# Mamba output projection in four quarters instead of two halves

## The edit

Each of the four items of the next image now makes two groups of four output matmuls (256 columns of the bank) and one 128x256 addition. The two groups stand at slots 8 and 10, the addition at slot 13; in the last item (15) the groups stand together at slot 2 and the addition at slot 4, ahead of the last image's early groups. Semaphore counts follow: `out_mm` and `res_added` count quarters for the first three images and halves for the last.

```diff
-PE_OUT = {8: (0,), 10: (1, 2), 11: (3,)}
+PE_OUT = {8: (0,), 10: (1,)}
+PE_LAST_OUT = 2
+DVE_LAST_OUT = 4
...
-        def image_output(k):
-            half = k % ITEMS_PER_IMAGE
-            return half if k >= ITEMS_PER_IMAGE and half < 2 else None
         def outputs_before(k):
-            return 2 * (k // ITEMS_PER_IMAGE - 1) + k % ITEMS_PER_IMAGE
+            return max(k - ITEMS_PER_IMAGE, 0)
...
-            def add_output(b, part, bank_, late=0):
-                wait(dve, out_mm, 2 * (b + late) + part + 1)
+            def add_output(k):
+                b, quarter = k // ITEMS_PER_IMAGE - 1, k % ITEMS_PER_IMAGE
+                wait(dve, out_mm, outputs_before(k + 1))
+                if quarter == 0:
+                    dve.wait_ge(load_res[b], 16)
+                dst = res[b][:, quarter * CHUNK // 2:(quarter + 1) * CHUNK // 2]
+                dve.tensor_tensor(dst, dst, work[0][:, 0:CHUNK // 2], ALU.add).then_inc(res_added, 1)
+            def add_last(part, late):
+                wait(dve, out_mm, outputs_before(ITEMS) + 2 * late + part + 1)
                 if part == 0:
-                    dve.wait_ge(load_res[b], 16)
-                dst = res_half(2 * b + part)
-                dve.tensor_tensor(dst, dst, bank_, ALU.add).then_inc(res_added, 1)
+                    dve.wait_ge(load_res[NB - 1], 16)
+                dst = res_half(2 * (NB - 1) + part)
+                dve.tensor_tensor(dst, dst, work[part], ALU.add).then_inc(res_added, 1)
...
-                    if s == DVE_OUT and image_output(k) is not None:
-                        add_output(k // ITEMS_PER_IMAGE - 1, image_output(k), work[0])
+                    if k >= ITEMS_PER_IMAGE and s == (DVE_LAST_OUT if k == ITEMS - 1 else DVE_OUT):
+                        add_output(k)
...
-                    if k >= 2 and image_output(k - 2) is not None:
-                        wait(pe, res_added, outputs_before(k - 2) + 1)
+                    wait(pe, res_added, outputs_before(k - 1))
...
+            def output_piece(k, i):
+                if i == 0 and k < ITEMS - 1:
+                    wait(pe, dt_ready, HALVES * (k + 1) + 1)
+                mm = project_out(k // ITEMS_PER_IMAGE - 1, 2 * (k % ITEMS_PER_IMAGE) + i,
+                                 work[0][:, 128 * i:128 * i + 128])
+                if i == 1:
+                    mm.then_inc(out_mm, 1)
+            def early_piece(r):
+                if r == 0:
+                    wait(pe, res_added, outputs_before(ITEMS))
+                mm = project_out(NB - 1, r, work[r // 4][:, 128 * (r % 4):128 * (r % 4) + 128], range(1))
+                if r % 4 == 3:
+                    mm.then_inc(out_mm, 1)
...
-                    if image_output(k) is not None:
-                        for r in PE_OUT.get(s, ()):
-                            if r == 0:
-                                wait(pe, dt_ready, HALVES * (k + 1) + 1)
-                            project_out(k // ITEMS_PER_IMAGE - 1, 4 * image_output(k) + r, work[0])
+                    if ITEMS_PER_IMAGE <= k < ITEMS - 1:
+                        for i in PE_OUT.get(s, ()):
+                            output_piece(k, i)
+                    if k == ITEMS - 1 and s == PE_LAST_OUT:
+                        output_piece(k, 0)
+                        output_piece(k, 1)
```

More of the change, by code:

```diff
@@ L912, in post @@
                 if b >= 2:
-                    wait(dve, out_mm, 2 * (b - 1))
+                    wait(dve, out_mm, ITEMS_PER_IMAGE * (b - 1))
                 rows = slice(j * CHUNK // 8, (j + 1) * CHUNK // 8)
@@ L919, in post @@
                                       ALU.mult).then_inc(gated, 1)
-            def add_output(b, part, bank_, late=0):
-                wait(dve, out_mm, 2 * (b + late) + part + 1)
+            def add_output(k):
[7 more added lines that the diff above has]
+                wait(dve, out_mm, outputs_before(ITEMS) + 2 * late + part + 1)
                 if part == 0:
-                    dve.wait_ge(load_res[b], 16)
-                dst = res_half(2 * b + part)
-                dve.tensor_tensor(dst, dst, bank_, ALU.add).then_inc(res_added, 1)
+                    dve.wait_ge(load_res[NB - 1], 16)
+                dst = res_half(2 * (NB - 1) + part)
+                dve.tensor_tensor(dst, dst, work[part], ALU.add).then_inc(res_added, 1)
             def statistics(layer, n):
                 if layer == 0:
-                    dve.wait_ge(res_added, n // 2 * 2 + 2 if n < TILES - 2 else n + 3)
+                    dve.wait_ge(res_added, 2 * n + 2 if n < TILES - 2 else outputs_before(ITEMS) + n - TILES + 5)
                     src = res_half(n)
@@ L951, in _ @@
                         times_c(n)
-                    if s == DVE_OUT and image_output(k) is not None:
-                        add_output(k // ITEMS_PER_IMAGE - 1, image_output(k), work[0])
+                    if k >= ITEMS_PER_IMAGE and s == (DVE_LAST_OUT if k == ITEMS - 1 else DVE_OUT):
+                        add_output(k)
                     if k == ITEMS - 1 and s in AT_EARLY_ADD:
-                        add_output(NB - 1, AT_EARLY_ADD.index(s), work[AT_EARLY_ADD.index(s)])
+                        add_last(AT_EARLY_ADD.index(s), 0)
                     if k == ITEMS - 1 and 0 <= s - AT_STATS < TILES - 2:
@@ L959, in _ @@
             for part in range(2):
-                add_output(NB - 1, part, work[part], 1)
+                add_last(part, 1)
                 statistics(0, TILES - 2 + part)
@@ L1175, in project_out @@
             def project_out(b, r, place, mambas=range(MAMBAS)):
-                q = r % 4
                 wait(pe, gated, HALVES * (ITEMS_PER_IMAGE * b + ITEMS_PER_IMAGE - MAMBAS + mambas[-1] + 1))
@@ L1180, in project_out @@
                 for g in sources:
-                    mm = pe.matmul(place[:, 128 * q:128 * q + 128],
-                                   y_gated[b % 2][:, g, r // 2, :, r % 2], w_out[g // 2][:, g % 2, :],
+                    mm = pe.matmul(place, y_gated[b % 2][:, g, r // 2, :, r % 2], w_out[g // 2][:, g % 2, :],
                                    start=(g == sources[0]), stop=(g == sources[-1]), skip_group_check=True)
-                if q == 3:
+                return mm
+            def output_piece(k, i):
[10 more added lines that the diff above has]
+                if r % 4 == 3:
                     mm.then_inc(out_mm, 1)
@@ L1230, in _ @@
                             transposes(g)
-                    if image_output(k) is not None:
-                        for r in PE_OUT.get(s, ()):
-                            if r == 0:
-                                wait(pe, dt_ready, HALVES * (k + 1) + 1)
-                            project_out(k // ITEMS_PER_IMAGE - 1, 4 * image_output(k) + r, work[0])
+                    if ITEMS_PER_IMAGE <= k < ITEMS - 1:
[4 more added lines that the diff above has]
+                        output_piece(k, 1)
                     if k == ITEMS - 1 and s in AT_EARLY_OUT:
                         for r in range(2):
-                            early = 2 * AT_EARLY_OUT.index(s) + r
-                            project_out(NB - 1, early, work[early // 4], range(1))
+                            early_piece(2 * AT_EARLY_OUT.index(s) + r)
                     if k == 0:
@@ L1246, in _ @@
                 sum_states(n)
-            wait(pe, res_added, 2 * (NB - 1) + 2)
+            wait(pe, res_added, outputs_before(ITEMS) + 2)
             for h in range(HALVES):
```

## The computation

```python
def _mamba(x, W_in, conv_w, conv_b, W_x, W_dt, b_dt, A_log, D_skip, W_out):
    xz = einsum('bld,ed->ble', x, W_in);  xc, z = split(xz, 2)
    xc = silu(causal_conv(xc, conv_w) + conv_b)
    dbc = einsum('ble,re->blr', xc, W_x)
    dt = softplus(einsum('blr,er->ble', dbc[..., :8], W_dt) + b_dt)
    Bm, Cm = dbc[..., 8:24], dbc[..., 24:];  A = -exp(A_log)
    # for each step: h = exp(dt*A) * h + dt*x*B ;  y = sum over 16 states of h*C
    y = (ys + xc * D_skip) * silu(z)
    return einsum('ble,de->bld', y, W_out)

b, c, h, w = x.shape                                  # 4, 128, 32, 32, float32
x = mamba1(x.reshape(b*h, w, c)) + mamba2(x.reshape(b*w, h, c)) + x     # shapes restored
out = relu(batch_norm(x, gamma0, beta0));  shortcut = x
out = conv3x3(out, onebit(w0));  out = relu(batch_norm(out, gamma1, beta1))
out = conv3x3(out, onebit(w1)) + shortcut
```

## The kernel as it stood

| what | value |
|---|---|
| measured time, median of 3 runs | 848.93 us (847.19 to 849.27) |
| span of the profiled execution (its own device time is not given apart from this) | 847.5 us |
| PE busy | 764.2 us (90%) |
| DVE busy | 750.4 us (89%) |
| ACT busy | 727.1 us (86%) |
| POOL busy | 713.4 us (84%) |
| product with C on DVE, 128x1024 | 1224 ns each, 95 times |
| addition of an output half, 128x512 | 678 ns each (median), 10 times |
| output matmul before the last group, 128x128 by 128 | 281 ns (median), 224 times |

### Profiler output for the unedited kernel

The page is one execution under the profiler, slowest core; times in us unless marked ns, Lnnn a source line. Parts: engine busy times, 40 slices in busy tenths (PEclk is TensorE's granted clock), DMA queues, the critical chain, the costliest instruction groups (busy, mean ns, idle before and its releaser), DMA issues.

```text
span 847.5 us, 13089 instructions
## 1 busy us (share of the span) xinstructions
PE 764.2 (90%) x4510; PEld 386.1 (46%) x4510; DVE 750.4 (89%) x476; ACT 727.1 (86%) x1301; POOL 713.4 (84%) x337
## 2 busy tenths in 40 slices
PE   8788989999999999898999998989999987678998
PEld 5534434343435453434353533434444433337876
DVE  2798999999999999999999999999999999984241
ACT  4889999999999999999999999999999999545050
POOL 0658999999999999999999999999999999980000
PEclk9799989999999999999999999999999999799999
DMA  7808071544335251527070717262534436000001
GB/s 201 299 4 272 26 250 52 184 143 158 144 113 189 84 210 57 229 67 260 29 271 28 251 51 251 76 223 79 195 108 145 159 101 224 2 1 1 1 37 63
DMA packets 39146, 110.97 MB, mean 131 GB/s; under 512 B 7244, under 2 KB 9384, under 8 KB 39080
## 3 DMA queue, kind: packets, MB, share of 16 engines
q1 hardware_dynamic: 37724, 109.84, 37.2%
q10 hardware_dynamic: 1356, 0.29, 0.2%
HBM read 106.97 MB, written 3.15 MB: 130 GB/s over the span
## 4 chain that ended last, share of the span: by engine, by line
DVE 27%; POOL 21%; PE 19%; issue 18%; ACT 12%; SPq 2%; DMA 1%; DVEq 0%; POOLq 0%; ACTq 0%
DVE state L894 13%; POOL state L598 10%; DVE bank L894 10%; POOL state L589 10%; PE bank L1283 8%; PE bank L1089 4%; ACT bank L694 3%; PE bank L1082 3%; ACT product L718 3%; ACT state L705 2%; DVE state L904 2%; POOL u L612 1%; ACT L753 1%; ACT dt L758 1%; SPq L406 1%
## 5 line engine op out<-in xcount | busy, mean ns | idle before, releaser
L598 POOL TENSOR_TENSOR state<-state,wide 128x1024 f32<-128x1024 f32 x161 | 378.1, 2368 | 10.0 <-DVE state L894 10.0
L589 POOL TENSOR_TENSOR state<-u,wide 128x1024 f32<-128x1024 f32 x128 | 301.7, 2369 | 11.9 <-PE bank L1089 11.7
L1089 PE MATMUL bank<-state,ident 64*64 64x512 f32 x2048 | 264.1, 627 | 0.5 <-POOL state L598 0.3
L894 DVE TENSOR_TENSOR_SCAN state<-state,bank 128x1024 f32<-128x1024 f32 x95 | 214.9, 2272 | 2.8 <-PE bank L1082 2.8
L718 ACT ACTIVATE product<-u_tok,b_tok 128x256 f32<-128x256 f32 x512 | 213.0, 499 | 2.3 <-PE bank L1082 1.8
L1082 PE MATMUL bank<-ident,product 128*128 128x128 f32 x1024 | 143.4, 285 | 67.9 <-ACT product L718 32.4
L1082 PEld LDWEIGHTS bank<-ident,product 128*128 128x128 f32 x1024 | 115.7, 146 | 164.2 <-issue 95.9
L694 ACT ACTIVATE bank<-dt,a_neg 128x512 f32<-128x512 f32 x256 | 166.0, 680 | 25.5 <-DVE state L894 16.8
L705 ACT ACTIVATE state<-dt,a_neg 128x512 f32<-128x512 f32 x256 | 167.0, 715 | 0.6 <-PE bank L1089 0.6
L894 DVE TENSOR_TENSOR_SCAN state<-bank,state 128x1024 f32<-128x1024 f32 x66 | 149.9, 2270 | 0.8 <-ACT bank L694 0.8
L894 DVE TENSOR_TENSOR_SCAN bank<-bank,state 128x1024 f32<-128x1024 f32 x62 | 141.6, 2284 | 3.8 <-ACT bank L694 2.9
(11 more groups left out here) (101 smaller groups left out, 509.3 us busy)
## 6 DMA issues: line engine op xcount, KB each, us to landing
wide<-bc_rows SPq DMA_DIRECT2D x176, 512.0 KB, 6.2
wide<-bc_rows SPq DMA_DIRECT2D x32, 256.0 KB, 3.5
x_t<-in_x_dram SPq DMA_DIRECT2D x4, 512.0 KB, 4.8
out_dram<-x_t SPq DMA_DIRECT2D x8, 256.0 KB, 2.0
k_room<-in_L_conv_w_dram SPq DMA_DIRECT2D x2, 576.0 KB, 4.7
bc_rows<-dbc SPq DMA_DIRECT2D x16, 64.0 KB, 1.6
state<-in_L_conv_W_in_dram SPq DMA_DIRECT2D x2, 256.0 KB, 3.9
x_tok<-in_x_dram ACTq DMA_DIRECT2D x1, 256.0 KB, 3.7
```

The costliest lines, as they stand in the source:

```text
L589: pool.tensor_tensor(tile(n), u[:, :, :], over_halves(b_wide[:, PLAIN.index(s), :]), ALU.mult).then_inc(plain_input, 1)
L598: pool.tensor_tensor(tile(n), tile(n), over_halves(c_wide[:, n % NST, :]), ALU.mult).then_inc(output_pool, 1)
L894: dve.tensor_tensor_scan(flat(target), flat(decay), flat(source), 0.0, ALU.mult, ALU.add).then_inc(scanned, 1)
L1089: return pe.matmul(y_sum[64 * h:64 * h + 64, b, :], weights[rows, :], source[rows, h, :], start=first, stop=last)
```

## Expected

The VectorE was taken to set the pace, GpSimd close behind; additions cancel, the first item's wait and up to 0.64 us in the last item are won, 0.27 us lost: about 1 us less, 848.0 us, between 846.2 and 849.5 us.

## On the chip

The edit hardly moved the run time (-0.26%).

| | before | the change |
|---|---|---|
| device time, median of 20 runs | 847.84 us (845.89 to 849.63) | 845.57 us (843.43 to 849.31) |
| ratio to before | 1 | 0.9974, 95% interval 0.9964 to 0.9983 |
| profiled execution, span | 847.5 us | 844.8 us |
| profiled execution, device time | not given | 846.57 us |
| DVE, PE, POOL busy | 750.4, 764.2, 713.4 us | 750.1, 766.3, 713.0 us |

The kernel became 2.3 us faster, a change of 0.26% that is clear of its interval. The page shows nearly the same busy times; what differs is found in the timelines.

The account below looks back on a forecast made before the run.

Parts of the forecast that it names:

- The additions were forecast to cost the same in quarters as in halves: VectorE, items with output: twelve quarter additions at 0.27 us and six halves at 0.54 us both make 3.24 us.
- the first output item's wait of 0.43 us: VectorE's wait for TensorE's transposes, late behind sixteen output matmuls; removing it was to win some 0.4 to 0.5 us.
- the tenths that GpSimd might have hidden: Items where GpSimd is equally tight and hides part of a quarter addition: perhaps some tenths of a us won.
- the twelfth quarter: One more addition on the VectorE in the last item, set against the gain at 0.27 us.
- up to the 0.64 us: Last item: gain of at most the 0.64 us that the VectorE waits there for output matmuls.
- TensorE, kept busier by the quarter's matmuls, resumes faster: Last item: TensorE may resume faster than after its long idle; eight transposes took 1.94 us there, 1.27 after a shorter one.
- The strongest way to the other side: Last item's matmuls and output's wait in six more items delay transposes or sums, some 0.4 us each: 851.5 us; slower 0.06.

## Afterwards

### Why the prediction was wrong

The forecast was 848.0 us, about 1 us below the 848.93 us then known, in a range of 846.2 to 849.5 us; the change measured 845.57 us, below the range, against 847.84 us. Half of the miss of 2.4 us is the reference: over 20 runs the kernel before is 1.1 us faster than over the first three. The other half is the change's gain, 2.3 us instead of 0.9 us.

In what follows an item is timed from the VectorE's gating in it to the gating in the next, and "the last item" is the stretch behind the gating in item 15. In it the VectorE waits for TensorE three times: at two early additions of the last image's output, and at the last gating.

**Items 4 to 14: right in the main.** The additions were forecast to cost the same in quarters as in halves, 12 x 0.27 = 6 x 0.54 = 3.24 us, with the first output item's wait of 0.43 us won besides and perhaps some tenths more. Each item with a quarter takes 44.47 us, 0.27 us more than the 44.20 us without, so the tenths that GpSimd might have hidden did not show. Items 4 to 14 became 0.69 us shorter together (490.11 to 489.42 us): 0.54 us in the first output item, and 0.27 us because the twelfth quarter stands in the last item; item 14 of the change, at 44.75 us, took back 0.28 us, and small differences make up the rest. The forecast set 0.27 us for that twelfth quarter against the gain once more, though it was already among the twelve.

The forecast laid the first item's wait to sixteen output matmuls alone. It took a low clock as well: TensorE's granted clock was 0.66 from 246 to 251 us in the trace before. In two other kernels with the same sixteen matmuls there, the clock was 1.00 in that stretch and the item took 44.73 us, without the wait. In the first trace of the change the clock was 0.66 too, and with eight matmuls there was no wait.

**The last item: the term that failed.** The prediction allowed it "up to the 0.64 us" that the VectorE waits at the first early addition. In the two traces the last item was 2.37 us shorter (41.76 to 39.39 us). The sum left out the waits behind the first: 2.52 us at the second early addition and 1.84 us at the last gating, which became 0.87 and 1.21 us. It took durations read from one trace as properties of the order of work. They are properties of TensorE's clock in that execution: behind an idle time of 3.07 us the same sixteen matmuls took 3.52 us in one trace and 1.95 us in the other. Nor does it hold that TensorE, kept busier by the quarter's matmuls, resumes faster: the eight transposes behind them took 1.06 us in one trace of the change and 1.94 us in another, as much as in the trace before.

**What sets the last item, and so the main cause.** The change gained more than the 0.7 us of items 4 to 14 because in most executions, as the times suggest, TensorE's clock no longer falls to its lower level in the later part of the last item, where TensorE's matmuls hold up the early additions and the gating; in the two traces the last item is 2.37 us shorter. Three measurements show that the clock decides its length. With the kernel before left as it was and only TensorE's idle times in the last item filled with matmuls that nothing reads, the clock stayed at 1.00, the last item took 38.74 us, and the kernel 845.53 us, ratio 0.9972 (0.9960 to 0.9983): the gain of the change without the change. With the change delayed by 2.05 us of VectorE work in item 10, its unaltered last item took 43.94 us at a clock of 0.81, and the kernel became 5.4 us slower than the change, not 2 us. And in a second trace of the change itself, an execution of 849.28 us, the last item took 44.01 us at a clock of 0.81, against 39.39 us at 0.96 in one of 846.57 us; the VectorE's three waits for TensorE, 6.92 against 2.29 us, are the whole difference. That most executions of the change have the short one is read from the times: 25 of its 32 executions lie below 847.0 us, and only three above 848.5 us, where the one with the long last item lies.

The Trainium skill's page "TensorE: Matmul & The Clock Gate" says in "Part 1: The HAM clock gate" that the clock has two levels, 1.2 and 2.4 GHz, and that how the same kernel meets them varies from run to run with the phase of the clock's activity monitor at its start. The traces agree on the levels and on the variation, granted clocks of 0.50 and 1.00 and 44.01 and 39.39 us for the same instructions; that the phase is the reason, no run here shows.

**The strongest way to the other side** was a kernel of 851.5 us, with the matmuls at slot 2 and the output's wait in six more items in the way of transposes and sums. Neither showed: the items with output take an even 44.47 us, apart from one of 44.75 us, and in the last item TensorE's idle time of 5.91 us shrank to 2.92 us ahead of the next transposes, which began 2.55 us into the item in both traces (at 724.42 and 724.08 us).

**A theory that fell.** That the matmuls which the change puts into the last item keep its clock up was the first explanation of the traces. Eight such matmuls at slot 2 in the kernel before gave a ratio of 0.9996 (0.9984 to 1.0008) and a last item of 41.62 us. The change restricted to image 2, with the same last item, gave 0.9994 (0.9985 to 1.0003), the change restricted to images 0 and 1 gave 0.9994 (0.9981 to 1.0007), and with nothing in the last item 0.9993 (0.9982 to 1.0004). Of these kernels only the whole change has an interval clear of 1; the intervals of the parts would still allow gains of up to 1.3 to 1.6 us and losses of up to 0.3 to 0.7 us.

**What stays open.** Every kernel has one trace (the change two), so how often the clock falls in its last item is inferred from the spread of the times and was not counted. How the shorter items and the matmuls at slot 2 share the rest of the gain, 2.27 - 0.69 = 1.6 us by the medians, is not settled, since no run of the parts was clear of zero. Why the clock falls less often in the last item of the change is open. The moment at which the item begins was the theory, but counted from the start of the execution the moment does not order the lengths: the delayed kernel's last item began at 721.59 us and took 43.94 us, that of the change began at 721.53 us and took 39.39 us. That leaving out additions in the kernel before shortened its last item to 40.25 us fits an effect of the moment, but that kernel gained 1.4 us where 2.0 to 3.1 us were expected. Filling the idle times made the last item 3.02 us shorter in the traces and the median 2.2 us lower, and that difference is open too.

### What to carry to other kernels

Where TensorE has idle times on a chain that sets the end, look at the granted clock stretch by stretch, and take no single trace for the length of such a part: here the same instructions took 39.39 or 44.01 us. A delay of 2.05 us ahead of it cost 5.4 us, so a gain of this kind may be lost again with the next edit; spare matmuls in the idle times gave the same 2.2 us by design, and with less spread (2.8 instead of 5.6 us over twelve runs). To tell a gain of work from one of timing, delay the changed kernel by a known amount and see whether it costs more than that, over many runs and not in one trace.

### What had not been expected of the hardware

TensorE's clock fell behind an idle time as short as 2.02 us, with two shorter ones ahead of it (1.79 and 0.69 us). TensorE's timeline of the kernel before, and then of the change:

```profile
755.63 1.94 PE L1082 MATMUL bank<-ident,product 128*128 128x128 f32 x8 [2.02 <-DVE state L904]
```

```profile
753.55 1.06 PE L1087 MATMUL bank<-ident,product 128*128 128x128 f32 x8 [2.02 <-DVE state L901]
```

Behind the same idle time the same eight transposes took 1.94 us in one and 1.06 us in the other; the mean clock from 754 to 760 us was 0.72 and 1.00.

The multiplication that was put in the changed kernel as a delay, in item 10, has both operands in SBUF, and a GpSimd product beside it took longer too. The first fence is the VectorE's timeline: a product of the same size with both operands in SBUF, made while GpSimd waited for it, then a product with C, and the added instruction. The second is GpSimd's timeline beside the last two:

```profile
23.41 1.22 DVE L859 TENSOR_TENSOR u<-dt,xc 128x1024 f32<-128x1024 f32 x1
...
524.94 1.23 DVE L902 TENSOR_TENSOR state<-bank,wide 128x1024 f32<-128x1024 f32 x1
...
526.41 2.12 DVE L962 TENSOR_TENSOR spare<-w_tap 128x1024 f32<-128x1024 f32 x1
```

```profile
525.08 2.37 POOL L587 TENSOR_TENSOR state<-u,wide 128x1024 f32<-128x1024 f32 x1
527.41 3.32 POOL L596 TENSOR_TENSOR state<-state,wide 128x1024 f32<-128x1024 f32 x1
```

The added instruction took 2.12 us instead of 1.22 us. The GpSimd product beside which it began took 2.37 us, the mean of such products, and the next one 3.32 us. The added instruction ended 1.08 us behind the end of the first, and the second GpSimd product 2.20 us behind the end of the added instruction, as if each had waited for the other; this is read from one place in one trace. The product with C, which reads one operand from PSUM, took 1.23 us beside the same GpSimd work.
